# Last batch: one Newton run for four tiles, with all transposes and inner rows ahead of the centring

### Which function is being tuned?

```python
def _L2_cond_ref(hidden_states, language_ids, W1, b1, W2, b2, gamma, beta):
    ...
    h = jnp.einsum('bsh,bha->bsa', hidden_states, w1) + b1[language_ids][:, None, :]
    h = jax.nn.relu(h)
    adapted = jnp.einsum('bsa,bah->bsh', h, w2) + b2[language_ids][:, None, :]
    x = hidden_states + adapted
    mean = jnp.mean(x, axis=-1, keepdims=True)
    var = jnp.mean(jnp.square(x - mean), axis=-1, keepdims=True)
    normed = (x - mean) * jax.lax.rsqrt(var + LN_EPS)
    return normed * gamma[language_ids][:, None, :] + beta[language_ids][:, None, :]

def _L3_cond_ref(x, language_ids, lora_A, lora_B, lang_embed):
    ...
    t = jnp.einsum('bsd,brd->bsr', x, A)
    lora_out = jnp.einsum('bsr,bdr->bsd', t, Bm) * SCALING
    return lora_out + emb[:, None, :]
...
    x = x + _L0_cond_ref(...)
    x = x + _L1_cond_ref(...)
    x = x + _L2_cond_ref(...)
    x = x + _L3_cond_ref(...)
```

### Which lines change?

In the last batch's list, the transposes and inner rows of tiles 2 and 3 move ahead of the centrings of tiles 0 and 1, and NORM, which ran once for tiles 0 and 1 and once for tiles 2 and 3, runs once for all four, behind the four centrings. The Newton instructions then work on four columns instead of two, and the scalings of all four tiles wait for it. GpSimd's four additions of beta, which stood in two steps, stand in one. The order of X3T, LOW and LORA of the four tiles changes with it. The other batches keep their order.

```diff
--- before.py
+++ after.py
@@ -208,12 +208,11 @@
 
     cut = ORDER_L1.index(("PV1", 1)) + 1
     return (ORDER_L1[:cut]
-            + [("X2T", 0), ("PV1", 2), ("HID", 0), ("X2T", 1), ("PV1", 3), ("ADP", 0), ("HID", 1), ("X2T", 2), ("SQ", 0),
-               ("U", 0), ("ADP", 1), ("SQ", 1), ("U", 1), ("HID", 2), ("X2T", 3), ("NORM", 0), ("SCALE", 0), ("SCALE", 1),
-               ("HID", 3), ("ADP", 2), ("SQ", 2), ("ADP", 3), ("U", 2), ("SQ", 3), ("U", 3),
-               ("X3T", 0), ("X3T", 1), ("LOW", 0), ("LOW", 1), ("NORM", 1),
-               ("SCALE", 2), ("LORA", 0), ("SCALE", 3), ("X3T", 2), ("LORA", 1), ("X3T", 3), ("LOW", 2), ("LORA", 2),
-               ("LOW", 3), ("LORA", 3)])
+            + [("X2T", 0), ("PV1", 2), ("HID", 0), ("X2T", 1), ("PV1", 3), ("ADP", 0), ("HID", 1), ("X2T", 2), ("ADP", 1),
+               ("SQ", 0), ("X2T", 3), ("HID", 2), ("SQ", 1), ("HID", 3), ("ADP", 2), ("U", 0), ("SQ", 2), ("ADP", 3), ("SQ", 3),
+               ("U", 1), ("U", 2), ("U", 3), ("NORM", 0), ("SCALE", 0), ("SCALE", 1), ("SCALE", 2), ("X3T", 0), ("SCALE", 3),
+               ("X3T", 1), ("LOW", 0), ("X3T", 2), ("LOW", 1), ("X3T", 3), ("LORA", 0), ("LOW", 2), ("LORA", 1),
+               ("LOW", 3), ("LORA", 2), ("LORA", 3)])
 
 
 ADAPTERS = ("X2", "X2T", "HID", "ADP", "SQ", "U", "NORM", "SCALE", "X3", "T3", "X3T", "LOW", "LORA")
@@ -584,7 +583,7 @@
                         if head and t == NT - 1:
                             add_beta(range(NT), head, i)
                     elif step[0] == "NORM" and not head:
-                        add_beta(range(step[1] * NT // 2, (step[1] + 1) * NT // 2), head, i)
+                        add_beta(range(NT), head, i)
                     elif step[0] == "X3":
                         t = step[1]
                         eng.wait_ge(x3_done, i * NT + t + 1)
@@ -1073,17 +1072,15 @@
                 eng.scalar_tensor_tensor(out=x1[:, t, :], in0=tile_of(step, i), scalar=rrec[:, t:t + 1],
                                          in1=x1[:, t, :], op0=ALU.mult, op1=ALU.add).then_inc(read(step, i), 1)
 
-            def norms_of(n, head, i):
-
-                tiles = NT if head else NT // 2
-                at = slice(n * tiles, n * tiles + tiles)
+            def norms_of(i):
+
                 si = st[:, :, :].bitcast(I32)
-                var, r, c, r_int = st[:, at, 3], st[:, at, 4], st[:, at, 5], si[:, at, 4]
-                base = (i + n) * NEWTON
-                eng.wait_ge(sq_done, i * NT + at.stop)
-                eng.tensor_scalar(var, st[:, at, 2], 1.0 / D, EPS, ALU.mult, ALU.add).then_inc(newton, 1)
+                var, r, c, r_int = st[:, :, 3], st[:, :, 4], st[:, :, 5], si[:, :, 4]
+                base = i * NEWTON
+                eng.wait_ge(sq_done, i * NT + NT)
+                eng.tensor_scalar(var, st[:, :, 2], 1.0 / D, EPS, ALU.mult, ALU.add).then_inc(newton, 1)
                 eng.wait_ge(newton, base + 1)
-                eng.tensor_scalar(r_int, si[:, at, 3], -0.5, 0x5F3759DF, ALU.mult, ALU.add).then_inc(newton, 1)
+                eng.tensor_scalar(r_int, si[:, :, 3], -0.5, 0x5F3759DF, ALU.mult, ALU.add).then_inc(newton, 1)
                 for k in range(base + 2, base + NEWTON, 3):
                     eng.wait_ge(newton, k)
                     eng.scalar_tensor_tensor(out=c, in0=var, scalar=-0.5, in1=r, op0=ALU.mult, op1=ALU.mult).then_inc(newton, 1)
@@ -1099,7 +1096,7 @@
                                          op0=ALU.add, op1=ALU.mult).then_inc(normed, 1)
 
             def scale(t, head, i):
-                eng.wait_ge(newton, (i + 1 if head else i + 1 + t // 2) * NEWTON)
+                eng.wait_ge(newton, (i + 1) * NEWTON)
                 eng.wait_ge(normed, i * NT + t + 1)
                 eng.wait_ge(xg_done, i * NT + t + 1)
                 eng.scalar_tensor_tensor(out=x1[:, t, :], in0=yb[:, t, :], scalar=st[:, t, 4:5], in1=x1[:, t, :],
@@ -1195,7 +1192,7 @@
                         eng.tensor_scalar(st[:, t, 1:2], st[:, t, 0:1], -1.0 / D, None, ALU.mult
                                           ).then_inc(mean_done, 1)
                     elif kind == "NORM":
-                        norms_of(step[1], head, i)
+                        norms_of(i)
                     elif kind == "U":
                         centre(step[1], i)
                     elif kind == "SCALE":
```

### Where does the old version spend its time?

How to read it: one execution, slowest core, us unless ns; L and a number is a source line. 1 busy time by engine, 2 the same in 40 slices (tenths; PEclk the granted TensorE clock), 3 DMA queues, 4 the chain that set the end, 5 groups by cost and what they waited for, 6 DMA issues and landing times.

```text
span 1276.6 us, 18385 instructions
## 1 busy us (share of the span) xinstructions
PE 1208.0 (95%) x6289; PEld 479.2 (38%) x6289; DVE 903.3 (71%) x1500; ACT 839.2 (66%) x1763; POOL 511.7 (40%) x445
## 2 busy tenths in 40 slices
PE   7999999999999999999989999999999999999995
PEld 4332443324442343323433244332443324433253
DVE  7876578766786658865598656986569855787556
ACT  5898348864588635985369853798438883388732
POOL 6505364044632366132751417605175053650212
PEclk9999999999999999999999999999999999999996
DMA  6304445136343273432633435424354154451110
GB/s 218 83 8 143 91 90 110 62 90 123 69 108 82 63 133 67 99 111 50 117 81 86 124 58 108 87 67 143 51 108 107 34 143 82 93 104 58 40 34 33
DMA packets 215322, 113.47 MB, mean 89 GB/s; under 512 B 166498, under 2 KB 189374, under 8 KB 215230
## 3 DMA queue, kind: packets, MB, share of 16 engines
q1 hardware_dynamic: 215168, 112.30, 39.0%
q10 hardware_dynamic: 62, 0.01, 0.0%
HBM read 40.81 MB, written 8.40 MB: 39 GB/s over the span
## 4 chain that ended last, share of the span: by engine, by line
PE 48%; ACT 23%; DVE 20%; issue 4%; DMA 1%; POOL 1%; SPq 1%; POOLq 0%; ACTq 0%; DVEq 0%
ACT banks L865 15%; PE bank L505 13%; PE banks L505 11%; PE banks L1539 9%; PE bank L1555 8%; DVE nmx L1147 7%; ACT big L921 3%; PE bank L1504 2%; DVE x L1105 2%; DVE prod L1136 2%; ACT bank L948 1%; PE banks L1467 1%; PE bank L1565 1%; SPq L684 1%; DVE tiles_in L1098 1%
## 5 line engine op out<-in xcount | busy, mean ns | idle before, releaser
L865 ACT ACTIVATE banks<-banks,nmx 128x512 f32<-128x512 f32 x512 | 342.6, 695 | 69.9 <-DVE nmx L1147 69.7
L1147 DVE TENSOR_REDUCE nmx<-banks 128x1 f32<-128x512 f32 x512 | 324.5, 682 | 22.3 <-PE banks L1467 21.8
L921 ACT ACTIVATE big<-banks 128x1024 f32<-128x1024 f32 x256 | 248.1, 1021 | 50.6 <-PE banks L1539 50.0
L505 PE MATMUL bank<-fT,w_hi 128*128 128x512 f16 x768 | 255.8, 379 | 0.6 <-DVE fT L1063 0.6
L1467 PE MATMUL banks<-KQ 97*128 97x512 f16 x512 | 196.6, 384 | 33.5 <-ACT banks L865 28.0
L625 POOL TENSOR_TENSOR x<-x,bo_rows 128x512 f32<-128x512 f32 x32 | 40.4, 1294 | 322.8 <-DMA x<-in_x_dram 322.8
L505 PE MATMUL bank<-fT,w_lo 128*128 128x512 f16 x384 | 145.4, 379 | 0.0
L1539 PE MATMUL banks<-KQ 98*128 98x512 f16 x512 | 142.0, 382 | 2.5 <-DVE q L1168 0.2
L542 POOL TENSOR_TENSOR split<-tiles_in,ones 128x512 f16<-128x512 f32 x56 | 61.5, 1098 | 200.8 <-DMA xT<-split 197.8
L1555 PE MATMUL bank<-big,V 128*32 128x512 f32 x1024 | 136.4, 605 | 0.0
L865 ACT ACTIVATION_READ_ACCUMULATOR banks<-banks,nmx 128x1 f32 x512 | 123.4, 241 | 0.0
(11 more groups left out here) (168 smaller groups left out, 1773.1 us busy)
## 6 DMA issues: line engine op xcount, KB each, us to landing
KQ<-half SPq DMA_DIRECT2D x384, 64.0 KB, 2.0
tiles_in<-in_x_dram SPq DMA_DIRECT2D x32, 256.0 KB, 8.0
x<-in_x_dram SPq DMA_DIRECT2D x8, 1024.0 KB, 5.4
out_dram<-x SPq DMA_DIRECT2D x32, 256.0 KB, 2.3
tiles_in<-in_fside_BxSxS_dram SPq DMA_DIRECT2D x28, 256.0 KB, 2.7
hT<-in_L_cond_W_dram SPq DMA_DIRECT2D x8, 256.0 KB, 3.9
w<-in_L_cond_W_dram SPq DMA_DIRECT2D x8, 256.0 KB, 4.0
b2r<-in_L_cond_b_dram SPq DMA_DIRECT2D x8, 256.0 KB, 4.4
```

The source lines that it names most:

```text
L505: mm = eng.matmul(out_ap, pairs[n][0], pairs[n][1], start=(first and n == 0), stop=(last and n == len(pairs) - 1))
L865: eng.activation(bank(step, i)[:, v, :], bank(step, i)[:, v, :], ACT.Exp, bias=nmx[:, t, h:h + 1], accum_out=esum[:, t, h:h + 1]).then_inc ...
L921: eng.activation(big[:, n % 2, 2 * u:2 * u + 2, :], bank(step)[:, :, :], ACT.Exp).then_inc(read(step), 1)
L1147: eng.tensor_reduce(nmx[:, t, h:h + 1], bank(step, i)[:, v, :], AX_X, ALU.max, negate=True).then_inc(max_done, 1)
```

### What were the times without the change?

| | us |
|---|---|
| median of 3 runs | 1279.25 |
| range of the runs | 1278.84 to 1279.36 |
| the profiled execution's own time | 1278.37 |
| its span in the trace | 1276.6 |
| PE busy (matmul) | 1208.0 (95%) |
| DVE busy | 903.3 (71%) |
| ACT busy | 839.2 (66%) |
| POOL busy | 511.7 (40%) |

### What was predicted before the run?

No engine was taken as full in the last batch: an engine-to-engine chain, its tail bounded by low-clock TensorE. First scaling near 1258.2 plus 11.9 us puts the last add at 1270.1, not 1274.11: 4.0 less, 1275.3 us (1273.8 to 1276.9).

### Did it help?

Run time stayed within half a per cent, down by 0.3%.

| | before | after |
|---|---|---|
| median time, us | 1279.25 | 1274.96 |
| ratio (95% interval) | | 0.997 (0.996 to 0.998) |
| range of 9 runs each | 1278.05 to 1279.67, and one outlier of 2033.12 | 1274.06 to 1277.3 |
| span of the profiled execution | 1276.6 | 1272.3 |
| end of the last value add (tile 3), where the changed stretch begins | 1244.97 | 1246.06 |

A forecast was written before the change was run, and what follows sets the result against it.

The forecast's parts named there:

- VectorE's centrings keep tile 3 back, as GpSimd adds rows at the same time: Last batch: tile 0's centring took 1.87 us beside GpSimd's adds, holding tile 3's transpose subtraction and TensorE until 1252.98.
- The fourth inner rows start near 1249.2, the last adapter product ends near 1252.1: Last batch on TensorE, centrings moved out: inner-row product near 1249.2, last adapter product ending near 1252.1 instead of 1257.95.
- The first scaling starts near 1258.2: After the last adapter product: row add 0.9, squares 0.9, two centrings 1.5, Newton 2.2; scaling starts near 1258.2.
- The Newton run of 2.2 us stands on the chain: Ahead of the first scaling: eleven Newton steps of 0.2 us, 2.2 in all; the second Newton is gone.
- The tail of four tiles takes 11.9 us, bounded by TensorE at its low clock: From first scaling to last add: TensorE 10.5 us for four tiles, scaling 0.75, last add 0.69; ends near 1270.1.
- The way to the other side, two pairs one after the other, to 1280.6 us: Tail rival: tiles don't overlap, two pairs of 8.64 us each end 17.3 us behind 1258.2, at 1275.5; time 1280.6.

### Why was the prediction right?

The forecast was 1275.3 us, 4.0 less than before; measured were 1274.96, 4.3 less (ratio 0.997, 0.996 to 0.998). The mechanism held, but two steps were missed in size, and the closeness of the number is partly luck. **The main cause:** in the last batch no work of a next batch fills the gaps, and the new order lets tile 3's row add (VectorE's adding of the adapter product, the last of the four) start 7.46 us behind the last value add instead of 13.00; the single Newton run then turns that lead into an earlier end. Neither half of the change does it alone. From the last value add to the last add (the stretch, in what follows) the kernel took 29.14 us before and 23.67 after. With Newton merged but the old order it took 29.32; with the new order but two Newton runs where the old one had them, 27.97; with two runs right behind one another in the new order, 26.06.

- **VectorE's centrings keep tile 3 back, as GpSimd adds rows at the same time: right, and shown.** Before, the centring of tile 0 took 1.87 us and that of tile 1 1.21. With GpSimd's additions cut to two columns, both took 0.75 us, and the stretch fell to 26.78 us. In the new order they come when GpSimd has finished (at 1252.33 us; the first centring starts at 1252.86), and take 0.69 to 0.74. Their length is the smaller part: VectorE's subtraction for tile 3, behind which its inner rows start, came 7.18 us behind the last value add before, 5.67 with the additions cut and 3.38 in the new kernel, so 1.5 us are GpSimd's doing and 2.3 the order's. The Trainium skill, "SBUF — State Buffer", section "SBUF: two separate sides", says that VectorE and GpSimd share one pair of ports, which either holds for a whole instruction, and that a VectorE operation takes part when it has two inputs in SBUF and the GpSimd one reads SBUF. The traces agree: the centring reads two SBUF tensors and went from 0.75 to 1.87 us, the row add beside the same additions reads one of its two tensors from PSUM and took 0.68 throughout.
- **The fourth inner rows start near 1249.2, the last adapter product ends near 1252.1: right.** Less the 1.09 us by which the stretch began later, they came at 1249.2 and 1251.8. The products ran at a granted clock of 1.00 (2.4 GHz), where before 0.50 (1.2 GHz) had met them behind 4.1 us of idleness. Filling that idle time in the old kernel with 17 matmuls gave inner rows of 0.83 instead of 1.44 us. The Trainium skill, "TensorE: Matmul & The Clock Gate", section "Part 1: The HAM clock gate", puts it that "the default state is throttled, and activity releases the throttle"; the run with the 17 matmuls agrees. The clock was not the main part: that run was 1.2 us shorter in the stretch, 27.91 us, and the same in time, as VectorE was still in its first Newton run and scalings when the products were done.
- **The first scaling starts near 1258.2: 0.8 us too late.** On the same scale it started at 1257.4. The terms named for it (row add 0.9, squares 0.9, two centrings 1.5, Newton 2.2) add up to 5.5 us, which behind 1252.1 is 1257.6: some 0.6 us of the forecast had no term. Measured from the end of the last adapter product (1252.88) to the first scaling (1258.52) were 5.64 us, so the 5.5 were near, but their parts were not. Tile 3's row add began 0.64 us behind that product, as the list puts the centring of tile 0 ahead of it; three centrings, not two, followed, 2.07 us; and the squares of the last tile on ScalarE, counted one behind the other with the centrings, ran beside them, from 1254.43, with the three centrings from 1254.32 to 1256.39. These misses nearly cancelled. A list that all engines follow orders each engine, not one engine behind another.
- **The Newton run of 2.2 us stands on the chain: right.** A second run right behind the first made the first scaling 1.93 us later and the time 1277.12 us.
- **The tail of four tiles takes 11.9 us, bounded by TensorE at its low clock: 0.7 us too much, and right only in part.** It took 11.21. The first tiles did meet the low clock (transposes 1.13 us, low-rank rows 1.06), but from 1264 us on the full one was granted again, and the last two tiles' low-rank rows took 0.62 us. The low clock had its price: with 27 matmuls laid into TensorE's idle time ahead of the tail it ran at full clock, and the tail took 9.91 us, close to the 9.6 us of VectorE's own work. But TensorE did not bound the tail to its end: from 1265.1 us on the chain of waits lies on ScalarE and VectorE, and of the 11.21 us VectorE was busy for 9.12, TensorE's matmuls for 7.57.
- **The way to the other side, two pairs one after the other, to 1280.6 us: did not happen.** Four tiles shared the tail in 11.21 us, against 17.3.

By these steps the forecast should have been too cautious: the stretch shrank by 5.5 us, not 4.0; of the 1.5 us between them 0.8 lie ahead of the first scaling and 0.7 in the tail. The median fell by only 4.3. In the profiled execution 1.09 us of the difference lies ahead of the stretch, which began later; in eight profiled kernels with nothing changed ahead of it, its start varied by 1.8 us. So the closeness of 1274.96 to 1275.3 owes something to an offset that the sum did not contain, and why it varies stays open.

### What carries over to other kernels?

Where tiles go through several engines with nothing else to fill in, do first, for all tiles, what feeds the engine that would wait, and put what only VectorE and ScalarE need behind it; then merge the short serial run of small instructions that all tiles share. Test the two together, as each alone looked worth little here (+0.2 and -1.2 us of the last stage, against -5.5 for both). Before an order is judged, look for VectorE operations with two SBUF inputs that lie beside GpSimd's work, and for idle time ahead of TensorE's next burst.

### What did the runs show of the hardware?

Filling an idle stretch of TensorE with 27 products that nobody reads made the new kernel 2.1 us faster in its median (1272.85, four runs from 1272.4 to 1273.23, against 1274.96, nine runs from 1274.06 to 1277.3; the two were not run side by side, but each beside a kernel before of 1279.25) and 1.3 us shorter in the stretch, from the last value add to the last add (22.38 against 23.67). Without them, the same tail, from the first scaling to the last add, took 11.21 us in the new kernel and 11.67 both with two Newton runs in a row and with the merging alone. The difference is where the full clock came back: the low-rank rows of the third and fourth tile took 0.62 and 0.62 us in the new kernel, 1.06 and 0.69 with the two runs in a row, 1.06 and 0.94 with the merging alone. The instructions of that tail and their order were the same in all three.
